# Another order of work inside the attention slots of a fused transformer layer

### What is the reference?

```python
def layer(x):                      # x: (8, 8192, 1024) f32
    h = layernorm(x)
    qkv = (h @ Wqkv.T + bqkv).reshape(b, n, 3, 16, 64).transpose(2, 0, 3, 1, 4)
    q, k, v = qkv                  # each (b, 16 heads, n positions, 64)
    energy = einsum('nqhd,nkhd->nhqk', q, k)     # at each position: 16 heads x 16 heads
    att = softmax(energy / sqrt(1024.))
    out = einsum('nhql,nlhd->nqhd', att, v).reshape(b, n, e)
    x = x + layernorm(out @ Wo.T + bo)

    def bitlinear(x, w, b):
        xq = act_quant(rmsnorm(x))               # 8 bit, one scale per row
        wq = clip(round(w / mean(abs(w))), -1, 1) * mean(abs(w))   # ternary
        return xq @ wq.T + b
    h = gelu(bitlinear(layernorm(x), w1, b1))    # 1024 -> 4096
    return x + layernorm(bitlinear(h, w2, b2))   # 4096 -> 1024
```

### Which lines change?

The order inside a slot changes on three engines. TensorE does the scores of tile s-4 first, the product with v after the first q/k block, and the transposes after the second. VectorE evicts the second half of v at the start of the next slot, ahead of the softmax, and moves the layernorm statistics behind the softmax. ScalarE does exp first, one weight step after the first q/k eviction where a slot has more than two, and the others at the slot's end. The mean slot moves from 30 to 25, so that there are 3 weight steps in a slot before it, and 1 or 2 after it. The loads of `w1` and `w2` move from SyncE's queue (during slots 63 and 65) to ScalarE's queue at slot 64.

```diff
 EPS = 1e-5
 MAGIC = 1536.0
 NST = 16
-MEAN_SLOT = 30
+MEAN_SLOT = 25
 LAG_S, LAG_O = 4, 5
 
 
...
                     write_v(s - 1)
                 if 0 <= s - LAG_S < nt:
                     read_v(s - LAG_S)
-                if s == nt - 1:
-                    sp.wait_ge(SM["w8S0"], 16 * 32)
-                    sp.wait_ge(SM["w8S1"], 16 * 32)
-                    sp.wait_ge(SM["tNm"], nt)
-                    sp.dma_start(out=w1[:].bitcast(BF16),
-                                 in_=w1scr.rearrange("p (a b) -> p a b", a=8)).then_inc(SM["w1L"], 16)
-                if s == nt + 1:
-                    sp.wait_ge(SM["pjR"], 24 * nst)
-                    sp.dma_start(out=w2[:].bitcast(BF16),
-                                 in_=w2scr.rearrange("p (a b) -> p a b", a=32)).then_inc(SM["w2L"], 16)
             flush_o(nst - 1)
             sp.wait_ge(SM["oF"], 16 * nst)
             sp.dma_start(out=b1b[:], in_=db1.partition_broadcast(128)).then_inc(SM["bL"], 16)
...
             for T in range(4):
                 turn(T)
             for s in range(nt + LAG_O):
+                if 0 <= s - LAG_S < nt:
+                    scores(s - LAG_S)
                 if s < nt:
                     proj_qk(s, 0)
-                if s + 4 < nt:
-                    turn(s + 4)
-                if s < nt:
-                    proj_qk(s, 1)
                 if s == mean_slot:
                     t.wait_ge(SM["oE"], s - LAG_O)
                     t.wait_ge(SM["totR"], 1)
...
                 if 0 <= s - LAG_O < nt:
                     attend(s - LAG_O)
                 if s < nt:
+                    proj_qk(s, 1)
+                if s + 4 < nt:
+                    turn(s + 4)
+                if s < nt:
                     proj_qk(s, 2)
-                if 0 <= s - LAG_S < nt:
-                    scores(s - LAG_S)
-                if s < nt:
                     proj_qk(s, 3)
                     proj_v(s, 0)
                     proj_v(s, 1)
...
                 s.activation(tT[(T // 4) % 2][:, :, 128 * (T % 4):128 * (T % 4) + 128], pX[:],
                              ACT.Copy).then_inc(SM["tE"], 1)
 
+            def preps(sl):
+                if sl < mean_slot:
+                    return min(64, 3 * max(sl - 3, 0))
+                return 64 + min(64, 64 * (sl - mean_slot) // (nt - 1 - mean_slot))
+
             for T in range(4):
                 evac_t(T)
             for sl in range(nt + LAG_O):
-                if 3 <= sl < mean_slot:
-                    todo = range(5 * (sl - 3) // 2, min(64, 5 * (sl - 2) // 2))
-                elif mean_slot <= sl < mean_slot + 32:
-                    todo = range(64 + 2 * (sl - mean_slot), 66 + 2 * (sl - mean_slot))
-                else:
-                    todo = range(0)
-                todo = list(todo) + [None] * (3 - len(todo))
+                todo = list(range(preps(sl), preps(sl + 1)))
+                if 0 <= sl - LAG_S < nt:
+                    expo(sl - LAG_S)
+                if sl == nt:
+                    s.wait_ge(SM["w8S0"], 16 * 32)
+                    s.wait_ge(SM["w8S1"], 16 * 32)
+                    s.wait_ge(SM["tNm"], nt)
+                    s.dma_start(out=w1[:].bitcast(BF16),
+                                in_=w1scr.rearrange("p (a b) -> p a b", a=8)).then_inc(SM["w1L"], 16)
+                    s.wait_ge(SM["pjR"], 24 * nst)
+                    s.dma_start(out=w2[:].bitcast(BF16),
+                                in_=w2scr.rearrange("p (a b) -> p a b", a=32)).then_inc(SM["w2L"], 16)
                 for u in range(4):
                     if sl < nt:
                         evac_qk(sl, u)
-                    if u == 0 and sl + 4 < nt:
+                    if u == 1 and sl + 4 < nt:
                         evac_t(sl + 4)
-                    if u == 2 and 0 <= sl - LAG_S < nt:
-                        expo(sl - LAG_S)
-                    if u < 3 and todo[u] is not None:
-                        prep(todo[u])
+                    if u == 0 and len(todo) > 2:
+                        prep(todo.pop(0))
+                for q in todo:
+                    prep(q)
 
             s.wait_ge(SM["avR"], nt)
             s.wait_ge(SM["oF"], 16 * nst)
...
                     own.wait()
                     own.done(v.tensor_scalar(wm127[:], wmean[:], 1.0 / 127.0, None, ALU.mult))
                     v.reciprocal(wsc[:], wmean[:]).then_inc(SM["mS"], 1)
+                if 1 <= s <= nt:
+                    evac_v(s - 1, 1)
+                if 0 <= s - LAG_S < nt:
+                    soft_a(s - LAG_S)
                 if s + 5 < nt:
                     ln_norm(s + 5)
                 if 0 <= s - LAG_O < nt:
                     evac_o(s - LAG_O)
                 if 0 <= s - LAG_S < nt:
-                    soft_a(s - LAG_S)
+                    soft_b(s - LAG_S)
                 if s + 6 < nt:
                     ln_stats(s + 6)
-                if 0 <= s - LAG_S < nt:
-                    soft_b(s - LAG_S)
                 if s < nt:
                     evac_v(s, 0)
-                    evac_v(s, 1)
 
             v.wait_ge(SM["avR"], nt)
             v.wait_ge(SM["oE"], nt)
```

### What does the profiler show before the change?

One profiled execution on the slowest core, in us unless ns is written; L12 is line 12 of the kernel. 1 busy time (PEld: TensorE's weight loads), 2 busy tenths in 40 slices (PEclk: granted clock), 3 DMA queues, 4 the chain that ended last, 5 costly groups with the idle time before them and its releaser, 6 DMA issues.

```text
span 3280.0 us, 58427 instructions; the slowest of 8 cores (3265.6 to 3280.0 us)
## 1 busy us (share of the span) xinstructions
PE 2950.5 (90%) x20295; PEld 1438.1 (44%) x20482; DVE 2374.8 (72%) x4042; ACT 1632.1 (50%) x1922; POOL 416.9 (13%) x1096
## 2 busy tenths in 40 slices
PE   4888888888871799999999999999999999999997
PEld 2344444443430344444444444444444444444443
DVE  2577776666663677778787777877778787777874
ACT  2677767877750344443444444344444444444342
POOL 3111111111000111111111111111111111111110
PEclk9999999999995899999999999999999999999999
DMA  9776767666546111111111111111111111111100
GB/s 144 181 199 185 197 159 179 170 176 180 156 133 178 33 42 33 44 38 36 46 33 48 34 42 40 35 47 33 46 36 40 42 34 48 33 45 38 36 23 26
DMA packets 283810, 268.16 MB, mean 82 GB/s; under 512 B 216064, under 2 KB 230400, under 8 KB 281088
## 3 DMA queue, kind: packets, MB, share of 16 engines
q1 hardware_dynamic: 230992, 148.47, 16.2%
q10 hardware_dynamic: 27648, 75.51, 8.1%
q0 software_dynamic: 24880, 40.42, 6.3%
HBM read 197.21 MB, written 75.50 MB: 83 GB/s over the span
## 4 chain that ended last, share of the span: by engine, by line
PE 43%; DVE 33%; issue 11%; ACT 6%; DMA 3%; DVEq 1%; SPq 1%; POOL 0%; ACTq 0%; POOLq 0%
PE pF L498 11%; PE pH L485 10%; PE pj L370 8%; PE pY L470 7%; DVE gq L843 4%; DVE pT L698 3%; DVE hb L821 3%; PE pG L458 3%; DVE yb L764 2%; DVE zb L785 2%; DVE fb L775 2%; DMA xs<-x 2%; ACT gT L610 2%; DVE bnz L790 1%; DVE bny L766 1%
## 5 line engine op out<-in xcount | busy, mean ns | idle before, releaser
L485 PE MATMUL pH<-w,uT 128*128 128x512 fp8e4 x4096 | 967.6, 379 | 5.7 <-DVE hb L821 4.2
L498 PE MATMUL pF<-w,gT 128*128 128x512 fp8e4 x4096 | 966.0, 379 | 3.6 <-DVE fb L752 3.6
L627 ACT ACTIVATE hb<-hb 128x512 f32<-128x512 f32 x512 | 320.5, 626 | 1088.1 <-DVE hb L821 1088.0
L498 PEld LDWEIGHTS pF<-w,gT 128*128 128x128 bf16 x4096 | 400.5, 98 | 486.3 <-issue 4.5
L370 PE MATMUL pj<-tT,wq 128*128 128x512 bf16 x1924 | 474.6, 390 | 131.4 <-DVE vn L671 105.3
L821 DVE SCALAR_TENSOR_TENSOR hb<-pH,two,b1b 128x512 f32<-128x512 f32 x512 | 380.7, 744 | 281.6 <-PE pH L485 274.7
L485 PEld LDWEIGHTS pH<-w,uT 128*128 128x128 bf16 x4096 | 390.3, 98 | 430.5 <-issue 7.8
L826 DVE TENSOR_REDUCE gm<-hb 128x1 f32<-128x512 f32 x512 | 346.8, 677 | 17.8 <-ACT hb L627 17.8
L370 PEld LDWEIGHTS pj<-tT,wq 128*128 128x128 bf16 x2048 | 188.6, 99 | 342.8 <-issue 154.4
L610 ACT ACTIVATE gT<-pG,mmag 128x1024 bf16<-128x1024 f16 x256 | 282.9, 1105 | 81.5 <-PE pG L458 81.5
L470 PE MATMUL pY<-wo,ol 128*128 128x512 bf16 x961 | 222.7, 385 | 25.7 <-DMA ol<-oscr 22.2
(11 more groups left out here) (97 smaller groups left out, 2865.1 us busy)
## 6 DMA issues: line engine op xcount, KB each, us to landing
wst<-w1T ACTq DMA_DIRECT2D x64, 512.0 KB, 5.5
wst<-w2T ACTq DMA_DIRECT2D x64, 512.0 KB, 4.9
xb<-x SPq DMA_DIRECT2D x64, 512.0 KB
out<-fb SPq DMA_DIRECT2D x64, 512.0 KB
xs<-x POOLq DMA_DIRECT2D x120, 256.0 KB, 5.0
vscr<-vn SPq DMA_DIRECT2D x128, 128.0 KB, 2.4
vh<-vscr SPq DMA_DIRECT2D x128, 128.0 KB, 5.8
oscr<-oT SPq DMA_DIRECT2D x16, 1024.0 KB, 7.9
```

The lines of the kernel that those rows point to most:

```text
L485: ins = t.matmul(pH[:, n % 3, :], uT[b % 2][:, et, :], w1[:, et, 512 * ch:512 * ch + 512], start=(et == 0), stop=(et == 7))
L498: ins = t.matmul(pF[:, 512 * half:512 * half + 512], gT[c % 2][:, kt, :], w2[:, kt, 512 * half:512 * half + 512], start=(kt == 0), stop=(k ...
L627: s.activation(hb[:, 512 * c:512 * c + 512], hb[:, 512 * c:512 * c + 512], ACT.Gelu).then_inc(SM["gE"], 1)
```

### What were the times without the change?

| | |
|---|---|
| median time | 3279.13 us |
| the profiled execution's own time | 3281.56 us |
| its span, slowest core (core 2) | 3280.0 us |
| PE / DVE / ACT busy over the span | 90% / 72% / 50% |
| stretch 300 to 400 us: PE, DVE, ACT busy, DMA share | 86.31, 76.24, 73.42 us, 0.72 |
| stretch 600 to 700 us: the same | 84.09, 69.74, 77.37 us, 0.69 |
| stretch 1000 to 1060 us: the same | 8.65, 22.35, 1.89 us, 0.63 |
| stretch 1200 to 3280 us (2080 us): the same | 2031.72, 1604.66, 895.74 us, 0.13 |

### What happened to the run time?

Change in run time: -3.6%.

The changed kernel takes 3158.99 us (median) against 3279.13 us. The ratio is 0.9638, with a 95% interval from 0.9621 to 0.9655, so about 119 us are gone. Some executions had the cores of one die or both at a lower clock and took longer; they are left out of the ratios, and where a kernel has only such executions the cores of its undisturbed die are given.

A forecast was written before the change was run, and what follows sets the result against it. The prediction took the attention stage to be bound by a loop across engines, with TensorE waiting for v's eviction. From 3279 us it took 106 for the slots and 8 for the drain: 3165 us, between 3138 and 3203.

The forecast's parts named there:

- the drain: After slot 63: slot 65's product waited 23.16 us for v behind the ternary weights' load; another queue was counted as 8 us saved.
- the reason that it gave for VectorE's part: On VectorE: freeing the bank of v's second half at the next slot's start lets each eviction meet a ready block.
- What bounds the stage: Attention stage: a loop across engines; TensorE waits 1.45 us of each 13.79 us slot for v's eviction behind the softmax.
- the change frees the bank of v's second half at the start of the next slot: VectorE's eviction of v: its second half's bank is freed as the next slot starts; no separate size given.
- 12.7 us a slot, 106 us gained: Slots 5 to 63: TensorE becomes the limit at 12.7 us a slot, so 843 us should become 737.
- The slot's own work on TensorE: Attention slots: without the wait for v's eviction, TensorE's work is about 12.35 us a slot.
- the 0.3 us of small waits: Part of the 12.7 us slot: a late weight load holds up evictions as the DMA share rises.
- the DMA share: Attention slots: three weight steps a slot raise it from 0.72 to about 0.87.
- what the later slots lost: Slots after the mean: 15.1 us each, stretched by order since VectorE and ScalarE are not full; expected at 12.7 us.
- The prediction's own doubt, that ScalarE would be held as it issues: Drain: moving the ternary weight loads to another queue may hold ScalarE while it issues; a reservation within the 8 us counted.

### Why was the prediction right in its total and wrong in its steps?

**The total.** It said 3165 us, between 3138 and 3203; 3158.99 was measured. That the total lies so near is in part luck: the slots gained 24 us more than it said (130 for 106) and the drain came out 19 us worse (11 longer for 8 shorter), and the reason that it gave for VectorE's part was wrong.

**What bounds the stage: right.** The prediction took the attention stage for a loop across engines, with TensorE waiting 1.45 us in a slot of 13.79 for an eviction of v that stands behind the softmax. After the change that wait is gone (the q/k blocks waited 105.3 us for v over the run before, 6.0 after) and most slots are 12.18 us of TensorE's own work.

**The main cause is that the orders of three engines changed together.** The new orders on TensorE, VectorE and ScalarE, with everything else as before, took 3163.3 us against 3279.7. None of the parts that were run alone does it: TensorE's order alone took 3411.0 us (slots of 15.1 and 17.9 us), VectorE's alone above 3410 us (17.07), the weight steps alone 3283.1 us. Taken out of the changed kernel, exp's place alone costs 90 us (3249.4 us, slots of 13.97) and VectorE's order 129 us (3288.4 us). ScalarE's order alone was not run, nor was TensorE's order taken out of the changed kernel, so that all three are needed is shown for VectorE's order and for exp's place, and not for TensorE's. The softmax runs through four stations: scores on TensorE, maximum and difference on VectorE, exp on ScalarE, sum and transposes on VectorE. Where all have it first in the slot, it has the rest of the slot to hide in. Where one has it late, the next stops with other work behind it: VectorE stood 4.2 us a slot for exp with TensorE's order alone changed, 5.9 us for the scores with its own order alone changed, ScalarE 4.2 us for its input with VectorE's order put back.

**Wrong step: "the change frees the bank of v's second half at the start of the next slot".** In VectorE's stream, the second half's eviction still follows the first half's directly; only the line between two slots was drawn elsewhere. What moved on VectorE is the first half of the softmax, ahead of the normalisation and the output's eviction, and the statistics, behind the softmax. Nor was it the second half's bank that TensorE waited for. There are three banks in turn and six blocks in a slot, so the second q/k block, the one with the wait of 1.45 us, takes the bank of the first half of v of the slot before, and that half's eviction stands at the end of VectorE's slot in both kernels. What the runs show in place of that step: once a v block has ended, its eviction no longer has a softmax in front of it. In the changed kernel the two evictions run at 302.34 and 303.81 us, as TensorE ends the v blocks, where before they started 2.8 us after the blocks had ended. The scores now stand after the last v block on TensorE, not before it, and this is how the order of the code explains it; no run moved the scores alone.

**Mis-sized: 12.7 us a slot, 106 us gained.** Slot 5 to slot 63 took 713.7 us, 12.3 a slot, so 130 us were gained. The slot's own work on TensorE, put at 12.35 us, was 12.18, and of the 0.3 us of small waits that the prediction added for late weight loads some 0.1 came. It had the DMA share right (0.87 forecast, 0.87 measured from 121 to 343 us), and the loads do land later (6.4 and 5.9 us against 5.5 and 4.9), but TensorE hardly feels it: 1.8 us idle in 221.8. Windows of the changed kernel before and after the mean, core 6 (length, PE, PEld, DVE, ACT, POOL busy, clock, DMA share, GB/s):

```profile
121.44:343.20 221.76, 219.94 (x2451) 108.53 (x2450) 189.46 (x306) 191.14 (x288) 35.44 (x72) 1.00 0.87 232
369.00:835.10 466.10, 463.40 (x5144) 226.68 (x5144) 392.26 (x629) 418.46 (x504) 61.43 (x126) 1.00 0.70 187
```

**Not explained: what the later slots lost.** The prediction gave the slots after the mean the same 12.7 us and said only that order stretches them. Before, they took 15.05 us. In the same kind of window, core 2, 32 slots, the clock was 0.95, and the waits of TensorE there:

```profile
487.00:967.90 480.90, 406.51 (x4258) 195.69 (x4322) 324.93 (x524) 369.92 (x439) 49.74 (x102) 0.95 0.62 162
```

```profile
L370 PE MATMUL pj<-tT,wq 128*128 128x512 bf16 x960 | 241.7, 395 | 72.3 <-DVE vn L671 58.0 <-issue 11.8 <-ACT qT L525 1.1
L381 PE MATMUL pj<-wq,tT 128*128 128x512 bf16 x512 | 117.6, 379 | 2.1 <-ACT kT L525 1.1 <-ACT qT L525 1.0
```

Some 74 us of idle time in 32 slots are 2.3 us a slot, 58.0 us of it for the eviction of v. (The 11.8 us of "issue" lie in rows with 7 matmuls of 8, so a part of them can be matmuls missing from the trace.) TensorE's busy time was 12.7 us a slot (406.51 / 32), and in the changed kernel it is 12.2 (463.40 / 38). Together these are the 2.8 us between 15.05 and 12.27. The half microsecond of busy time goes with the clock: blocks of 8 matmuls that take 1.89 us elsewhere took up to 3.35 us there behind a wait. By an estimate from the mean clock of 0.95, between levels of 2.4 and 1.2 GHz, 480.9 us lose about 24 us of full-speed time, 0.75 us a slot. In the changed kernel's windows the clock is 1.00.

**The thinner weight steps: 18 us.** With the orders changed and the loads on SyncE's queue, the old step numbers took 3163.3 us and the new ones 3144.9; slot 5 to slot 63 took 732.2 and 714.1. The prediction had no term of its own for them.

**Wrong sign: the drain.** The prediction counted the drain (from the product with v of slot 63 to that of slot 68) 8 us shorter, as the product of slot 65 would no longer wait behind the ternary weights on one queue. It got 11 us longer (66.3 to 77.2), and that wait grew from 23.2 to 42.8 us. With only the two loads put back on SyncE's queue, at their old times, the drain took 63.2 us and the kernel 3144.9 us; the queue and the time of issue were not told apart. The prediction's own doubt, that ScalarE would be held as it issues, was not the reason: the two issues took 0.33 and 0.90 us. Three loads of 10 MB in all (4 + 4 + 2) ran at once, issued between 847.07 and 847.62 us, and the read of v, issued at 846.65 us, landed only 39.8 us later, with the last of them. The Trainium skill, page "DMA: Bandwidth & Descriptors", section "Issuing engines are not separate DMA queues", says that DMAs started by different engines run on the same 16 DMA engines and interleave, and that only the time to issue is saved; this trace agrees, with 39.8 us to land 128 KB from another queue.

**The sum in measured terms:** orders 3279.7 to 3163.3 (-116), steps to 3144.9 (-18), the two loads on ScalarE's queue at slot 64 to 3159.0 (+14).

### What carries over to other kernels?

Where a chain runs through several in-order engines, try the order on all of them at once, with the chain's piece first on each; a part alone can turn a gain of 116 us into a loss of 130, so a single failed part says nothing of the whole. Before taking a bank as the one that holds an engine up, count which block wants it and whose eviction frees it. Read orders as a cycle over the slots, not from the top of the loop body: moving a call over the slot's boundary may change nothing. A large load that nobody waits for yet is best kept behind the small read that somebody does wait for; another queue does not get it out of the way.

### What did the hardware show that was not expected?

- The read of v, 128 KB, landed after 39.8 us beside 10 MB of loads from two other queues, although it was issued first; in the kernel with the loads on SyncE's queue and `w2` issued behind it, the longest landing of any such read was 24.2 us. Why it gets so little of the engines was not tried.
- SyncE's issue of the next store took 32.44 us while those loads ran, and the later reads of v, on the same queue, were issued only from 881.16 us on.
- TensorE's clock before the change was 1.00 in the slots with waits of mostly 1.45 us, 1.8 at most (124 to 455 us), and 0.95 in those where half of the waits were 2.0 us and more, 2.5 at most (487 to 968 us). In one of the latter the block of 8 matmuls after a wait of 2.00 us took 2.78 us, and in the next, after 1.45 us, 1.89 us; not every wait of 2.0 us was followed by a slower block. The trace shows the two together, not that the wait alone does it.

```profile
605.26 2.78 PE L370 MATMUL pj<-tT,wq 128*128 128x512 bf16 x8 [2.00 <-DVE vn L671]
...
620.62 1.89 PE L370 MATMUL pj<-tT,wq 128*128 128x512 bf16 x8 [1.45 <-DVE vn L671]
```
